# The B product of a selective scan moved to DVE, under a new order of all work

### Which function is being tuned?

```python
x_dbl = u @ xproj_w.T
dt, Bm, Cm = jnp.split(x_dbl, [DT_RANK, DT_RANK + DSTATE], axis=-1)
dt = jax.nn.softplus(dt @ dt_w.T + dt_b)
A = -jnp.exp(A_log)
def step(h, inp):
    dt_t, B_t, C_t, u_t = inp
    dA = jnp.exp(dt_t[..., None] * A)
    h = dA * h + (dt_t * u_t)[..., None] * B_t[:, None, :]
    y = jnp.einsum('bdn,bn->bd', h, C_t)
...
mx = silu(s6(xn, xproj_w, dt_w, dt_b, A_log, D_p))      # then u, z, r, hx from mx; chunked attention
# then: a gated feed-forward, attention of 16 heads, and two layers of windowed attention of 8 heads with feed-forwards
```

### What was edited?

`b_rows` is gone; DVE forms `dbu` straight from psum. `l_vals` gets a fifth block, for the first half's last block in the second layer, and `inv_sum` one slot for each group. The orders of all engines are new; only their beginnings are shown here.

```diff
-        n += [("PE", "b_spread", m), ("ACT", "b_rows", m), ("POOL", "dbu", m), ("ACT", "da", 2 * m), ("ACT", "da", 2 * m + 1),
+        n += [("PE", "b_spread", m), ("DVE", "dbu", m), ("ACT", "da", 2 * m), ("ACT", "da", 2 * m + 1),
...
     "PE": """
-        2.dt_fold@0 0.xr_turn@1 1.xr_turn@2 0.bc@1 0.dt@2 1.bc@0 1.dt@3 0.c_spread.0@1 0.c_spread.1@4 0.c_spread.2@2 0.c_spread.3@5 0.c_spread.4@6
+        0.xr_turn@0 2.dt_fold@1 0.bc@2 1.xr_turn@3 0.dt@4 1.bc@3 0.c_spread.1@5 1.dt@6 0.c_spread.2@7 0.b_spread.2@4 0.b_spread.3@0 0.b_spread.1@1
+        1.b_spread.2@2 0.b_spread.0@3 1.b_spread.0@3 0.c_spread.0@1 0.b_spread.4@6 0.c_spread.6@1 0.y_sum.0@4 1.b_spread.1@5 0.y_sum.1 1.c_spread.0@0
...
     "DVE": """
-        0.ln_stats.0 1.ln_stats.0 2.skip 0.mean_sq 1.mean_sq 0.normed.0 0.xr 1.xr 2.dt_folded 2.decay 1.normed.0 2.bias_split 0.bc_split 0.sp_relu 0.sp_1pe
-        1.bc_split 1.sp_relu 0.sp_rest 0.dt_sum 0.dtu 1.sp_1pe 2.halved 2.bias_operands 0.scan.0 0.scan.1 0.hc.0 0.scan.2 0.scan.3 1.sp_rest 0.hc.1 1.dt_sum
...
-        1.scan.10 1.scan.11 1.hc.5 1.scan.12 1.scan.13 1.hc.6 1.scan.14 1.scan.15 0.mx 0.v_rows 1.v_rows 1.hc.7 2.score_bias 2.mix 0.z 0.q_cols 0.r 0.k_cols
-        2.scales 2.scaled_w1 0.score_max 1.mx 2.mixed 2.hidden_bias 0.probs 1.z 1.q_cols 1.r 1.k_cols 0.hr 1.score_max 0.gated 0.ln_stats.1 1.probs
...
+        0.ln_stats.0 0.mean_sq 1.ln_stats.0 0.xr 1.mean_sq 0.normed.0 2.skip 1.xr 2.dt_folded 2.bias_split 0.bc_split 0.sp_relu 0.sp_1pe 1.bc_split
+        0.sp_rest 0.dt_sum 0.dtu 2.decay 0.dbu.0 0.dbu.1 0.scan.2 0.scan.1 0.scan.0 1.sp_relu 0.hc.0 1.sp_1pe 0.dbu.2 0.scan.3 1.sp_rest 1.dt_sum
+        0.hc.1 0.dbu.3 0.scan.4 0.scan.5 1.dtu 0.dbu.4 1.dbu.0 0.scan.7 0.hc.2 1.scan.1 1.scan.0 0.scan.6 1.dbu.1 0.dbu.5 0.scan.9 2.bias_operands
+        0.hc.3 0.scan.8 0.hc.4 0.dbu.6 1.scan.3 1.scan.2 1.dbu.3 1.hc.0 0.scan.11 0.scan.12 0.scan.10 2.halved 0.hc.5 0.scan.13 0.dbu.7 1.dbu.2 1.hc.1
+        1.scan.4 0.scan.15 0.hc.6 0.scan.14 1.scan.6 0.hc.7 1.scan.5 1.hc.2 2.ffw 1.scan.7 1.dbu.4 1.hc.3 1.scan.9 0.mx 1.scan.8 1.dbu.5 1.hc.4
+        1.scan.10 2.mix 1.scan.11 1.dbu.6 1.hc.5 1.scan.13 1.scan.12 1.hc.6 0.z 1.dbu.7 0.k_cols 2.score_bias 0.q_cols 1.scan.14 1.scan.15 1.hc.7
+        0.v_rows 0.score_max 1.mx 2.scaled_w1 0.probs 1.z 1.q_cols 1.k_cols 0.r 0.hr 1.normed.0 1.score_max 0.gated 1.probs 1.r 0.ln_stats.1 1.v_rows
...
     "POOL": """
-        2.zeros 0.dbu.0 0.dbu.1 0.dbu.2 0.dbu.3 0.dbu.4 0.dbu.5 0.dbu.6 1.dbu.0 0.dbu.7 1.dbu.1 1.dbu.2 1.dbu.3 1.dbu.4 1.dbu.5 1.dbu.6 1.dbu.7 2.tables
+        2.zeros 2.tables 0.qk_sum.0.0 0.k_rot.0.0 0.qk_sum.0.1 0.k_rot.0.1 1.qk_sum.0.0 1.k_rot.0.0 1.qk_sum.0.1 1.k_rot.0.1 0.qk_sum.1.0 0.k_rot.1.0
...
     "SP": """
-        0.load 1.load 2.fetch.0 2.fetch.2 2.fetch.3 2.fetch.1 2.fetch.8 2.fetch.5 2.fetch.4 2.fetch.6 2.fetch.7 2.fetch.12 2.fetch.9 2.fetch.11 2.fetch.10
-        2.bias_rows 2.fetch.13 0.spill_keys 0.spill_queries 0.restack 1.spill_keys 1.spill_queries 1.restack 0.max_spill 0.max_stack 1.max_spill 1.max_stack
+        2.fetch.0 2.fetch.4 0.load 1.load 2.fetch.6 2.fetch.1 2.fetch.2 2.fetch.9 2.fetch.7 2.fetch.13 2.fetch.10 2.fetch.3 2.fetch.11 2.fetch.12
+        2.bias_rows 2.fetch.5 2.fetch.8 0.spill_keys 0.spill_queries 0.restack 1.spill_keys 1.spill_queries 1.restack 0.max_spill 0.max_stack
...
+                def dbu(m):
+                    rows = blocks(ready("b_spread", m), HALF)
+                    dve.wait_ge(*at("dtu"))
+                    if m >= 2:
+                        dve.wait_ge(*all_of("scan", [(2 * m - 4,), (2 * m - 3,)]))
+                    tt(blocks(A(S6_DBU[m % 2], 2), HALF), rows, A(DTU).unsqueeze(1).to_broadcast([P, 2, HALF]), ALU.mult).then_inc(sem("dbu"), 1)
...
-                def b_rows(m):
-                    ps = ready("b_spread", m)
-                    if m >= 2:
-                        act.wait_ge(*at("dbu", m - 2))
-                    fn(A(S6_B[m % 2], 2), ps, ACT.Copy).then_inc(sem("b_rows"), 1)
...
-                def dbu(m):
-                    pool.wait_ge(*at("b_rows", m))
-                    pool.wait_ge(*at("dtu"))
-                    if m >= 2:
-                        pool.wait_ge(*at("scan", 2 * (m - 2) + 1))
-                    tt(blocks(A(S6_DBU[m % 2], 2), HALF), blocks(A(S6_B[m % 2], 2), HALF), A(DTU).unsqueeze(1).to_broadcast([P, 2, HALF]), ALU.mult).then_inc(sem("dbu"), 1)
```

More of the change, by code:

```diff
@@ L138, in preparation @@
 def preparation():
-    return [("SP", "fetch", i) for i in range(len(FETCHES))] + [
+    return [("POOL", "zeros")] + [("SP", "fetch", i) for i in range(len(FETCHES))] + [
         ("PE", "dt_fold"), ("DVE", "dt_folded"), ("ACT", "decay_exp"), ("DVE", "decay"), ("DVE", "skip"), ("DVE", "bias_split"), ("SP", "bias_rows"),
-        ("POOL", "zeros"), ("DVE", "halved"), ("DVE", "bias_operands"), ("PE", "bias_products"), ("DVE", "score_bias"), ("DVE", "ffw"),
+        ("DVE", "halved"), ("DVE", "bias_operands"), ("PE", "bias_products"), ("DVE", "score_bias"), ("DVE", "ffw"),
         ("ACT", "gate_sig"), ("DVE", "mix"), ("PE", "mix_products"), ("DVE", "mixed"), ("DVE", "scales"), ("POOL", "tables"), ("PE", "shift_products"), ("DVE", "hidden_bias"), ("DVE", "scaled_w1")]
@@ L174 @@
[L174 to L185, removed]
@@ new lines @@
+        0.xr_turn@0 2.dt_fold@1 0.bc@2 1.xr_turn@3 0.dt@4 1.bc@3 0.c_spread.1@5 1.dt@6 0.c_spread.2@7 0.b_spread.2@4 0.b_spread.3@0 0.b_spread.1@1
+        1.b_spread.2@2 0.b_spread.0@3 1.b_spread.0@3 0.c_spread.0@1 0.b_spread.4@6 0.c_spread.6@1 0.y_sum.0@4 1.b_spread.1@5 0.y_sum.1 1.c_spread.0@0
+        1.b_spread.4@6 0.b_spread.5@3 0.b_spread.6@7 0.y_sum.2 0.c_spread.3@5 0.c_spread.4@3 1.b_spread.3@5 0.y_sum.3 0.y_sum.4 0.c_spread.7@3
+        0.b_spread.7@7 0.c_spread.5@5 1.y_sum.0@0 0.y_sum.5 1.c_spread.1@5 1.y_sum.1 1.b_spread.5@7 1.b_spread.6@2 1.c_spread.2@5 0.y_sum.6
@@ new lines @@
+        1.c_spread.6@1 0.y_sum.7 1.b_spread.7@3 1.y_sum.2 1.c_spread.3@5 1.c_spread.4@6 1.y_sum.3 2.shift_products@5 0.z_in@4 1.c_spread.5@7 1.y_sum.4
+        0.v@6 0.u_in@2 1.v@7 2.bias_products@2 1.y_sum.5 0.r_in@1 1.c_spread.7@4 0.scores@3 1.y_sum.6 2.mix_products@2 1.y_sum.7 1.z_in@6 1.u_in@0
+        1.r_in@4 0.probs_turn@3 0.av@0 1.scores@6 0.h_out@3 1.probs_turn@6 1.av@7 1.h_out@1 0.fx_turn@0 0.f_gate.1@3 0.f_gate.0@4 0.f_gate.2@0
+        0.f_up.1@6 0.f_up.2@7 0.f_up.0@1 0.f_down@0 1.fx_turn@1 1.f_gate.1@3 1.f_gate.0@4 1.f_up.2@6 0.ax_turn@7 1.f_gate.2@5 1.f_up.1@0 0.k_in@4
@@ new lines @@
+        1.f_up.0@7 0.q_in@5 1.f_down@6 0.v_in@7 1.ax_turn@0 1.k_in@1 1.q_in@0 0.row_scores.0.0@6 0.row_scores.1.2@4 0.row_scores.1.1@2
+        0.row_scores.1.0@0 0.row_scores.0.1@6 0.row_scores.1.3@4 1.row_scores.0.3@0 0.max_turn@7 1.row_scores.1.0@2 1.row_scores.0.0@4
+        1.row_scores.0.2@6 1.row_scores.1.1@0 1.row_scores.1.6@2 1.row_scores.1.4@4 1.row_scores.0.6@6 0.pair_scores.0.0@0 0.pair_scores.1.0@4
+        1.row_scores.1.7@0 0.head_values.0.0@2 1.row_scores.1.3@3 0.pair_scores.0.1@5 1.row_scores.0.7@0 0.head_values.1.0@7 1.row_scores.1.2@3
@@ new lines @@
+        0.pair_scores.1.1@5 0.head_values.0.1 1.row_scores.0.4@0 0.head_values.1.1 1.row_scores.0.1@5 0.pair_scores.2.0@3 1.row_scores.0.5@0
+        0.o_turn.0@2 1.row_scores.1.5@5 1.v_in@3 0.pair_scores.3.0@0 0.pair_scores.2.1@3 0.o_turn.1@7 1.max_turn@5 0.head_values.2.0@6
+        0.pair_scores.3.1@3 0.head_values.2.1 0.head_values.3.0@7 0.o_turn.2@5 0.head_values.3.1 0.o_turn.3@0 0.ao_turn@7 1.pair_scores.0.1@5
+        1.pair_scores.0.0@3 0.heads_out@7 1.pair_scores.0.2@1 1.pair_scores.1.0@5 1.head_values.0.0@0 1.pair_scores.0.3@3 1.head_values.0.1
@@ new lines @@
+        1.pair_scores.1.1@1 1.head_values.0.2 1.pair_scores.1.3@3 1.head_values.1.0@7 1.head_values.0.3 1.pair_scores.1.2@5 0.y_turn.0@1
+        1.head_values.1.1 1.pair_scores.2.1@2 1.pair_scores.2.0@0 0.lqk_in.0.0.0@4 1.head_values.1.2 1.pair_scores.2.2@5 1.head_values.2.0@0
+        1.head_values.1.3 0.lqk_in.0.0.1@1 1.pair_scores.2.3@2 1.pair_scores.3.0@4 1.head_values.2.1 1.head_values.2.2 1.pair_scores.3.1@6
+        0.lqk_in.0.1.0@2 1.o_turn.1@1 1.o_turn.0@3 1.head_values.3.0@4 1.head_values.2.3 0.lqk_in.0.1.1@5 1.pair_scores.3.2@6 1.head_values.3.1
@@ new lines @@
+        1.pair_scores.3.3@2 0.lk_turn.0.0@0 1.head_values.3.2 1.head_values.3.3 0.lq_turn.0.0@7 1.o_turn.2@0 1.o_turn.3@6 0.l_scores.0.0@2
+        0.lq_turn.0.1@7 1.ao_turn@4 0.lk_turn.0.1@5 1.heads_out@4 0.lp_turn.0.0.0@1 0.l_scores.0.1@6 0.lv_in.0.1@0 0.lv_in.0.0@2 1.y_turn.0@5
+        0.lp_turn.0.0.1@4 1.lqk_in.0.0.0@3 1.lqk_in.0.0.1@6 0.lp_turn.0.1.0@2 1.lqk_in.0.1.1@5 1.lv_in.0.0@4 0.l_values.0.0@3 1.lqk_in.0.1.0@6
+        1.lv_in.0.1@7 0.lp_turn.0.1.1@0 1.lq_turn.0.0@1 0.lo_turn.0.0@2 0.l_values.0.1@3 1.lk_turn.0.0@5 0.l_out.0.0@6 0.lo_turn.0.1@7
@@ new lines @@
+        1.l_scores.0.0@0 1.lq_turn.0.1@7 0.l_out.0.1@2 0.y1_turn.0@7 1.lk_turn.0.1@6 0.f_centre.0@5 1.l_scores.0.1@3 1.lp_turn.0.0.1@2
```

(69 more changed lines are left out.)

85 lines of the change are left out of this document (14 added, 71 removed).

### What did one profiled run look like?

The page is one execution under the profiler, slowest core; times in us unless marked ns, Lnnn a source line. Parts: engine busy times, 40 slices in busy tenths (PEclk is TensorE's granted clock), DMA queues, the critical chain, the costliest instruction groups (busy, mean ns, idle before and its releaser), DMA issues.

```text
span 302.4 us, 4824 instructions; the slowest of 8 cores (295.8 to 302.4 us)
## 1 busy us (share of the span) xinstructions
PE 234.3 (77%) x1778; PEld 148.8 (49%) x1778; DVE 204.0 (67%) x480; ACT 171.2 (57%) x427; POOL 57.7 (19%) x56
## 2 busy tenths in 40 slices
...
GB/s 144 208 271 234 1 2 0 0 0 0 3 0 0 0 0 134 171 115 0 7 2 7 2 3 0 20 34 60 15 1 3 0 52 2 0 67 7 3 0 35
DMA packets 9831, 12.12 MB, mean 40 GB/s; under 512 B 1025, under 2 KB 8266, under 8 KB 9674
## 3 DMA queue, kind: packets, MB, share of 16 engines
...
## 4 chain that ended last, share of the span: by engine, by line
DVE 34%; PE 33%; ACT 18%; issue 6%; DMA 5%; SPq 2%; POOL 0%; DVEq 0%; ACTq 0%; POOLq 0%
DVE area L1195 9%; ACT area L1628 7%; DVE neg_max L1302 4%; PE psum L793 4%; PE psum L530 4%; PE psum L736 3%; PE psum L776 3%; PE psum L827 3%; DMA staged_rows<-in_rows 3%; ACT L1430 2%; DMA query_stack<-split_scratch 2%; DVE area L1349 2%; ACT area L1637 1%; PE psum L922 1%; DVE area L1350 1%
## 5 line engine op out<-in xcount | busy, mean ns | idle before, releaser
L530 PE MATMUL psum<-cst,area 128*128 128x128 f32 x198 | 32.7, 295 | 18.6 <-DVE area L1120 6.4
L1708 POOL TENSOR_TENSOR area<-area 128x512 f32<-128x512 f32 x8 | 10.2, 1271 | 156.3 <-DVE area L1350 156.3
L530 PEld LDWEIGHTS psum<-cst,area 128*128 128x128 f32 x198 | 22.6, 147 | 29.5 <-ACT area L1628 8.0
L1575 ACT ACTIVATE area<-psum 128x1024 f32<-128x1024 f32 (+1 forms) x24 | 20.4, 880 | 16.3 <-PE psum L736 11.1
L1628 ACT ACTIVATE area<-psum,lmax,invn 128x128 f32<-128x128 f32 x64 | 28.5, 468 | 1.6 <-DVE lmax L1366 1.6
L1702 POOL TENSOR_TENSOR area<-area 128x512 f32<-128x512 f32 x16 | 21.3, 1336 | 40.5 <-DVE area L1195 19.2
L622 PE MATMUL psum<-area,cst 128*128 128x256 f32 x64 | 22.7, 492 | 7.7 <-DVE area L1203 7.7
L1302 DVE TENSOR_REDUCE neg_max<-psum 128x2 f32<-128x768 f32 (+3 forms) x22 | 23.6, 1120 | 5.5 <-PE psum L736 5.2
L1504 ACT ACTIVATE area<-area,colp 128x256 f32<-128x256 f32 x32 | 15.7, 504 | 17.7 <-DVE area L1195 15.7
L736 PE MATMUL psum<-bcst 128*128 128x128 bf16 x128 | 23.5, 281 | 0.0
L622 PEld LDWEIGHTS psum<-area,cst 128*128 128x128 f32 x64 | 14.8, 249 | 12.8 <-DVE area L1203 10.4
...
## 6 DMA issues: line engine op xcount, KB each, us to landing
wts<-in_wts SPq DMA_DIRECT2D x1, 3114.0 KB, 12.6
...
```

The lines of the kernel that those rows point to most:

```text
L530: ins = nc.tensor.transpose(ps[:, j * 128:(j + 1) * 128], src[:, j * 128:(j + 1) * 128], ident)
L1575: fn(head_probs(g, jk).rearrange("p i e n -> p e i n"), ps, ACT.Exp).then_inc(sem("exps"), 1)
```

### How fast was the old version?

| what | before |
|---|---|
| median of 3 runs | 304.38 us (303.0 to 305.12) |
| span of the profiled execution, slowest core | 302.4 us |
| spans of the eight cores | 295.8 to 302.4 us |
| busy PE, DVE, ACT, POOL | 234.3, 204.0, 171.2, 57.7 us |
| chain that ended last, share DVE, PE, ACT | 34%, 33%, 18% |

### What did the forecast say?

The prediction took DVE as the limit of the scan stage, busy 9.8 us of every 10. Its sum was 304.4 + 1.5 (products) + 6 (late bcst) - 7 (order after the scans) = about 305 us, range 299 to 311.

### Faster or slower?

Run time went up by 3.4%.

| what | before | after |
|---|---|---|
| median of 6 runs each | 305.31 us (303.0 to 307.39) | 315.86 us (314.29 to 317.19) |
| ratio, 95% interval | | 1.0339 (1.0274 to 1.0404) |
| span of the profiled execution, slowest core | 302.4 us | 312.2 us |
| spans of the eight cores | 295.8 to 302.4 us | 304.1 to 312.2 us |
| busy DVE, ACT, POOL | 204.0, 171.2, 57.7 us | 201.5, 161.1, 36.0 us |

What follows compares the result with a forecast made beforehand.

Steps and rivals of the forecast that it cites:

- Sixteen products on DVE cost 11 us and give 9.5 us back, 1 to 2 us net: Scan stage: sixteen psum products add 11 us to DVE, unslowed scans and other steps return 9.5 us; entered as +1.5 us.
- bcst lands at about 25 us, because 5.5 MB lie ahead of it on one queue: Kernel start: the constants needed by every spread of B or C, fetched behind 3114 KB of window weights, land at about 25 us.
- DVE idles until 25 us, and the last scan ends at 75 us instead of 68: Before the first scans: DVE lies idle from 17 or 18 to 25 us, delaying the last scan's end; entered as +6 us.
- The order after the scans gives back 6 to 8 us: After the scans: half 1's mx follows 1.hc.7 almost at once, half 0's comes amid half 1's scans; entered as -7 us.
- The later stages keep their steps with small swaps, for which I put zero: Stages after those terms: steps stay the same apart from small swaps, entered as zero.
- The rival named: Kernel start: bcst lands by 20 us through earlier large transfers, removing the early loss, about 299 us; no separate chance given.

### Why was the prediction wrong?

The main cause of the 10.5 us is a constant that lands too late. The change moved the fetch of the table of constants (bcst), which every spread of B and C needs, behind 3114 KB of weights that are first used in the last layers. It landed at 24.3 us, and DVE, which limits the scans, sat idle for 9.8 us with dt*u ready at 18.5 us. With that one fetch moved forward and nothing else, the kernel took 0.9994 of the time before (0.9944 to 1.0043) instead of 1.0339. A second cause is the new order of the 16-head attention: with the old order put back there the time fell by 1.5 to 1.7%. Most of that is lost on the slowest cores alone, in a stretch in which their granted clock stayed at 0.50 for longer. A gain of 1.7% stands against the two.

In the measured times the late constant is +10.5 us, the order of the heads +5.0, and the product with the order up to the split of the queries (the step ahead of the 16-head attention) -5.2. They are differences of one chain of kernels and so add up to the whole by construction; that they can be told apart is shown by the constant, worth 3.4% with the new order of the heads and 3.5% with the old. The forecast was 305 us, about no change. Point by point:

- **Sixteen products on DVE cost 11 us and give 9.5 us back, 1 to 2 us net.** Right within the noise. With the product alone moved in the kernel before, and PE's sums of y put ahead of the spreads, the time was 1.0006 of before (0.9965 to 1.0046), and the last scan came 0.4 us later. A pair of scans took 1.97 us beside POOL and 1.39 us without; an operation that reads psum took 0.69 us either way. By the Trainium skill, SBUF — State Buffer, section "Who interferes with whom", a DVE instruction with two SBUF inputs contends with a GpSimd instruction that reads SBUF; the scan has two such inputs, and the product with the rows of C and the new product have one; the trace agrees with it by the numbers above. What the forecast did not see is a cost that the change's new order avoids: in the old order the same product cost 2.4%, since PE's list had spreads ahead of the sums, and DVE waited 7.9 us in four places for a sum.
- **bcst lands at about 25 us, because 5.5 MB lie ahead of it on one queue.** Right: 24.3 us. By the Trainium skill, DMA: Bandwidth & Descriptors, section "Queues, rings and completion order", an engine's ring takes its descriptors in order; the trace agrees, with 17.9 us from issue to landing behind the window weights and 6.4 us when fetched early.
- **DVE idles until 25 us, and the last scan ends at 75 us instead of 68.** The step that failed by its size. The landing was taken for the end of the wait. PE still had seven spreads, the product's own as the last of them, and a dt to work through, or 4 us, and DVE started at 28.4 us. On the medians of the cores the last scan started at 78.4 us against 65.8, 12.6 us later and not 7; with the fetch moved forward it started at 68.1 us, so 10.3 us of that are the constant. In the sum it stood with 6 us, and it cost 10.5.
- **The order after the scans gives back 6 to 8 us.** Nearly right: between the last scan and the last split it gave back 8.5 us, and 8.9 us with the constant early. The mechanism held: half 1's mx started 3.1 us after the last scan instead of 9.8 us, on the slowest cores. In the list of before nine steps stood between the last product with C and that mx, not eight.
- **The later stages keep their steps with small swaps, for which I put zero.** The step that failed altogether; it cost 5 us. Eight of half 1's sixteen row scores now stood behind or between half 0's pair scores and head values; before it was one. At that place PE ran at half clock and was busy 10.00 of 10 us, so what was inserted, 0.6 to 2.6 us at a time, made DVE wait: 12.4 us instead of 5.2 before the row maxima, the last of which started 36.6 us after the split instead of 29.0. In exchange, half 0's first exponential came 21.7 us after the split instead of 27.0. With the fetch moved forward and the old order of that attention put back, the time fell by 1.5%. But the late maxima are not the whole path to this loss: the later stages gave most of them back, and the median core gained only 0.6 us by the old order, the slowest 4.9 us (spans of 301.9 and 297.0 us).

So two terms were short by 4.5 and 5 us, and on the same side; the range of 299 to 311 us had no room for that. The rival named, that bcst lands by 20 us, did not happen; it landed at 24.3.

How the order of the heads leads to the long slow stretch stays open. In the kernel after, two cores started their last exponential 4 to 8 us after the six others, and had been at 0.50 the longest. With the new order of the heads, the constant late or early, the slowest core took 6.4 and 6.1 us more than the median core; with the old order, in the kernel before and in the three that put it back, 1.6 to 2.5 us more. So the order and the late rise go together, but no run changed one of them without the other.
